# Transposing the probabilities ahead of the second output projection on TensorE

### Which function is being tuned?

```python
H, K = 16, 128
def _cross_attention(q_in, kv_in, wq, bq, wk, bk, wv, bv, wo, bo, bias_k, bias_v):
    b, q_len, _ = q_in.shape
    t = kv_in.shape[1]
    qh = (q_in @ wq + bq).reshape(b, q_len, H, K)
    kh = (kv_in @ wk + bk).reshape(b, t, H, K)
    vh = (kv_in @ wv + bv).reshape(b, t, H, K)
    kh = jnp.concatenate([kh, jnp.broadcast_to(bias_k, (b, 1, H, K))], axis=1)
    vh = jnp.concatenate([vh, jnp.broadcast_to(bias_v, (b, 1, H, K))], axis=1)
    logits = jnp.einsum('bqhk,bthk->bhqt', qh, kh) / jnp.sqrt(jnp.asarray(K, q_in.dtype))
    weights = jax.nn.softmax(logits, axis=-1)
    ctx = jnp.einsum('bhqt,bthk->bqhk', weights, vh).reshape(b, q_len, H * K)
    return ctx @ wo + bo
...
x = res + _cross_attention(h, xf_1, ...)
...
x = res + _cross_attention(h, xf_2, ...)
```

### Which lines change?

In each step TensorE transposes the probabilities of pair t + 1 before, and no longer after, the second half of the output projection of pair t. No other instruction is changed, on any engine, and neither is any wait.

```diff
@@ -1954,10 +1954,10 @@
                 if there(m):
                     two_products("k", m, (3, 4), O0)
                     two_products("q", m, (3, 4), O1)
+                if there(a):
+                    transpose_probs(a)
                 if there(n):
                     project_out(n, 1)
-                if there(a):
-                    transpose_probs(a)
                 if there(g):
                     value_fifth(g)
                     two_products("v", g, (3, 4), R1)
```

### What did one profiled run look like?

How to read it: one execution, slowest core, us unless ns; L and a number is a source line. 1 busy time by engine, 2 the same in 40 slices (tenths; PEclk the granted TensorE clock), 3 DMA queues, 4 the chain that set the end, 5 groups by cost and what they waited for, 6 DMA issues and landing times. The chain is left out here.

```text
span 2187.6 us, 47874 instructions
## 1 busy us (share of the span) xinstructions
PE 2036.0 (93%) x19010; PEld 1703.5 (78%) x19010; DVE 1375.4 (63%) x2958; ACT 930.8 (43%) x2620; POOL 816.7 (37%) x1243
## 2 busy tenths in 40 slices
PE   7799999999997999999999999999999699898875
PEld 6688788787876788888888888888888576676653
DVE  6877869566762564555555564545554348878796
ACT  3344454454542434443444444343434344344432
POOL 1110111010102674655546675554644324233341
PEclk9899999999998999999999999999999899999987
DMA  7010000020002001000032100000010300000000
GB/s 258 4 31 18 24 11 25 29 98 16 7 11 77 21 1 35 7 21 21 2 102 69 64 2 21 21 21 21 1 59 2 97 5 1 19 7 6 6 6 10
DMA packets 65691, 68.54 MB, mean 31 GB/s; under 512 B 16128, under 2 KB 61248, under 8 KB 64576
## 3 DMA queue, kind: packets, MB, share of 16 engines
q1 hardware_dynamic: 65472, 65.49, 9.4%
HBM read 54.99 MB, written 10.49 MB: 30 GB/s over the span
## 5 line engine op out<-in xcount | busy, mean ns | idle before, releaser
L1897 PE MATMUL l2a_ps_y<-l_wo,l2a_oT 128*128 128x256 f32 x1024 | 241.9, 379 | 2.4 <-ACT l2a_oT L1535 2.4
L1897 PEld LDWEIGHTS l2a_ps_y<-l_wo,l2a_oT 128*128 128x128 f32 x1024 | 194.3, 190 | 29.0 <-ACT l2a_oT L1535 2.7
L1564 ACT ACTIVATE l2a_exps<-l2a_ps_s,l2a_shift 128x65 f32<-128x65 f32 x512 | 156.0, 326 | 0.0
L1535 ACT ACTIVATE l2a_oT<-l2a_ps_o 128x512 f32<-128x512 f32 x128 | 69.5, 595 | 188.8 <-PE l2a_ps_o L1882 188.8
L1559 ACT ACTIVATE l2a_fifth_v<-l2a_ps_r 128x256 f32<-128x256 f32 x64 | 24.5, 383 | 269.3 <-PE l2a_ps_r L1789 269.3
L1789 PE MATMUL l2a_ps_o<-l2a_hidden,shared 128*128 128x256 f32 x512 | 133.1, 383 | 2.6 <-POOL l2a_h_half L1386 2.0
L1668 DVE SCALAR_TENSOR_TENSOR l2a_kT<-l2a_ps_o,cols,l2a_second_sum_k 128x256 f32<-128x256 f32 x64 | 31.0, 484 | 165.1 <-PE l2a_ps_o L1789 160.4
L1564 ACT ACTIVATION_READ_ACCUMULATOR l2a_exps<-l2a_ps_s,l2a_shift 128x1 f32 x512 | 112.1, 219 | 0.0
L1789 PEld LDWEIGHTS l2a_ps_o<-l2a_hidden,shared 128*128 128x128 f32 x512 | 96.6, 191 | 16.7 <-issue 2.8
L1789 PE MATMUL l2a_ps_r<-shared,late 128*128 128x256 f32 x384 | 96.6, 388 | 13.9 <-DVE l_fourth_sums L1685 13.6
L2485 DVE TENSOR_TENSOR_SCAN shared<-t_wT,shared 128x256 f32<-128x256 f32 x128 | 103.0, 870 | 0.3
(11 more groups left out here) (315 smaller groups left out, 5555.5 us busy)
## 6 DMA issues: line engine op xcount, KB each, us to landing
f_c_tile<-in_ctx SPq DMA_DIRECT2D x16, 256.0 KB, 3.6
between<-f_final SPq DMA_DIRECT2D x16, 256.0 KB, 2.1
inside<-l2a_res SPq DMA_DIRECT2D x8, 512.0 KB, 3.6
f_x_tile<-in_x SPq DMA_DIRECT2D x8, 256.0 KB, 6.4
shared<-in_l_w SPq DMA_DIRECT2D x2, 1024.0 KB, 10.7
l_mlp_w<-in_l_mlp_w SPq DMA_DIRECT2D x2, 1024.0 KB, 10.2
shared<-in_l_wv SPq DMA_DIRECT2D x1, 2048.0 KB, 16.4
f_x_tile<-between SPq DMA_DIRECT2D x8, 256.0 KB, 2.8
```

Source lines behind the costliest of these rows:

```text
L1535: nc.scalar.activation(oT[u][:].rearrange("d e n t -> d (e n t)"), o_bank[u][:], ACT.Copy).then_inc(o_ready, 1)
L1564: last = nc.scalar.activation(exps[e][:, m, :], score_bank[e][:, m * KEYS:(m + 1) * KEYS], ACT.Exp, bias=shift[e][:, m:m + 1], scale=scale ...
L1897: nc.tensor.matmul(y_bank[r][:, u * DIM:(u + 1) * DIM], oT[u][:, r, h], wo[:, 2 * p + h, :], start=(p == 0 and h == 0 and u == 0), stop=Fa ...
```

### How fast was the old version?

| | |
|---|---|
| time, median of 3 | 2189.39 us (2184.1 to 2189.9) |
| the profiled execution: time, span | 2189.39 us, 2187.6 us |
| mean granted TensorE clock | 0.971 of full speed |
| TensorE (PE) busy | 2036.0 us, 93% |
| TensorE weight load (PEld) busy | 1703.5 us, 78% |
| VectorE (DVE) busy | 1375.4 us, 63% |
| ScalarE (ACT) busy | 930.8 us, 43% |
| GpSimd (POOL) busy | 816.7 us, 37% |
| output projections (L1897) | 1024 matmuls, mean 379 ns |
| transposes of the probabilities (L1864) | 256, median 273 ns |

### Did it help?

The kernel now needs 2.6% more time.

The changed kernel takes 2244.45 us (median of 4, 2243.95 to 2247.66) against 2188.58 us before: the ratio is 1.0262, with a 95% interval of 1.0244 to 1.0280. It is slower by some 56 us. The profiled execution has a span of 2244.9 us, before 2187.6 us.

The account below looks back on a forecast made before the run. The prediction took TensorE as the bound in the wide attentions: 63 steps x 0.8 us (0.76 us delay, 0.06 us refilled pipeline) = 50 us, and 2189.4 + 50 = 2240 us, range 2229 to 2252.

Parts of the forecast that it names:

- any wait is added to the end: In the wide attentions, TensorE is busy in all of the 200 us shown, so whatever makes it wait lengthens the kernel.
- 0.76 us of delay: At the transposes' new place, they would start at about 1207.88 and not 1207.12, waiting for the second half of the probabilities.
- 0.06 us for the refilled pipeline: At the four transposes after a wait: they take 0.66 us, against 0.60 with full queues.
- the one step of the old trace that has no projection in front: The very first step: probabilities end at 735.53, first transpose starts at 735.59, after 0.64 us of idle TensorE.
- 63 such steps: The stage has 64 steps, the last without next probabilities to transpose; 63 times some 0.8 us makes 50 us.
- the VectorE chain hangs on a TensorE result: VectorE's forming of the second half of the probabilities follows key products (3, 4) in PSUM, so it doesn't slip or shrink.
- an earlier copy of the transposed probabilities: The gain of the earlier transposes in each step, claimed to free nothing, as TensorE had no wait there.

### Why was the prediction right, and what it missed?

**What bounds the stage.** The prediction held that TensorE alone sets the pace of the wide attentions, so that any wait is added to the end. So it is: before, it was busy in 200 of 200 us there, and after the change the wait added in a step came back in full in the interval to the next one, 0.80 to 0.82 us in 56 of the 63 intervals. Nothing later in the step took it up, except in the last two steps (below).

**The cause.** The prediction said that TensorE would reach the transposes before their operand is there and would wait for VectorE. That is what costs the 56 us. The second half of the probabilities is formed by VectorE behind the sums of the key products. That chain can begin only 0.66 us before TensorE gets to the new place, it takes 1.36 us, and the hand-over takes 0.06 us: TensorE arrives 0.76 us too early, in each ordinary step. In the trace of the changed kernel the waits of TensorE ahead of the transposes come to 41.9 us in 64 places, against 1.2 us in 3 before. With the probabilities formed earlier, in time in which VectorE sat idle, the same TensorE order takes 2189.88 us, ratio to before 1.0001 (0.9989 to 1.0012). That shows outright that the 56 us are the wait for late probabilities and what follows from it, and that the order of the matmuls has no price of its own that these times could show. The VectorE move alone, in the old order, changes nothing (ratio 0.9995, 0.9978 to 1.0012).

**The size per step.** Forecast 0.76 us of delay and 0.06 us for the refilled pipeline, from one normal step and from the one step of the old trace that has no projection in front. Measured 0.81 us. The trace shows why it is more than the 0.59 us that the wait row has: that row counts only from the end of the matmul before, while the matmuls otherwise overlap (rows of 0.59 us that start 0.43 us apart), and the four transposes after a wait take 0.66 us, in a full queue 0.60 us. So 0.59 + 0.16 + 0.06 us is the price of a step. With one matmul of the projection, 0.43 us, put in front of the transposes, the cost fell to 0.37 us a step and the time to 2217.36 us; with two, 0.86 us, to nothing (2190.55 us).

**The count and the sum.** The prediction took 63 such steps: 63 x 0.81 us = 51.0 us, against 50 us forecast. Measured from the first transpose to the last matmuls of the stage, the change costs 55.3 us; the rest lies in four steps that were not like the others.

**What was missed.** The prediction took all steps to be alike and said that the VectorE chain hangs on a TensorE result and so does not slip. In two steps, those that transpose the fourth pair of heads of each attention, it hangs on GpSimd, which is late there:

```profile
787.43 0.48 DVE L1668 SCALAR_TENSOR_TENSOR l2a_kT<-l2a_ps_o,cols,l2a_second_sum_k 128x256 f32<-128x256 f32 x1 [1.59 <-POOL l2a_second_sum_k L1386]
...
789.02 0.82 PE L1864 MATMUL l2a_ps_s<-ident,l2a_probs 128*128 128x128 f32 x4 [2.00 <-DVE l2a_probs L1625]
789.63 3.45 PE L1897 MATMUL l2a_ps_y<-l_wo,l2a_oT 128*128 128x256 f32 x8
```

TensorE waits 2.00 us instead of 0.59 us, and the projection behind it takes 3.45 us instead of 1.89 us, most of it at half the clock (a granted clock of 0.54 over these 3.45 us). The two intervals there cost 4.0 us in place of 1.6 us, twice: 4.8 us that were in no term (1.41 us of longer wait and 1.56 us of slower matmuls make 3.0 us a step, and the old order had already paid some 0.6 us of it by waits of its own there). GpSimd itself waits 0.53 us there for a query sum of VectorE, which VectorE reaches late, as it first adds up weight blocks and scales the next tokens in this step (779.5 to 784.6 us); that is read from the trace and no run tests it. The old trace had the hint, a wait of 0.28 us ahead of the transposes in just these two steps (at 784.70 and 1288.67 us), where all others after the first had none:

```profile
784.70 0.66 PE L1864 MATMUL l2a_ps_s<-ident,l2a_probs 128*128 128x128 f32 x4 [0.28 <-DVE l2a_probs L1625]
```

The prediction also held that an earlier copy of the transposed probabilities frees nothing, as TensorE had no wait there. In the last two steps it had, as the old trace shows:

```profile
1713.76 1.15 PE L1854 MATMUL l2a_ps_s<-l2a_kT,l2a_qT 128*64 128x65 f32 x32 [0.88 <-DVE l2a_pT L1632]
1722.15 1.16 PE L1882 MATMUL l2a_ps_o<-l2a_pT,l2a_v 64*64 64x64 f32 x64 [0.79 <-DVE l2a_pT L1632]
```

After the change these two waits are gone, while the waits ahead of the transposes are 1.46 and 1.06 us there; together the two steps cost 1.0 us and not 1.6 us. The whole sum is then 51.0 + 4.8 - 0.6 = 55.2 us, against 55.3 us in the trace and 56 us between the medians. So the mechanism and the size per step were right, and the forecast fell some 4 us short of the measured time, about as much as the two long steps added.

### What carries over to other kernels?

When an engine that is always busy works in program order, moving an instruction forward is free only if its operand is ready at the new place; compare the end of the producer's chain with the time at which the engine gets there, and count the difference once for each step. The work that stood in front was cover: it has to be as long as the lateness (here 0.76 us; 0.43 us left 0.37 us of cost, 0.86 us left none in an ordinary step), and more brought nothing. If an earlier place is wanted, move the producer first, into its own idle time; and look for steps in which another engine holds the producer up, for there the same move cost four times as much (3.2 us against 0.81 us).

### What did the runs show of the hardware?

After a wait of 2.00 us TensorE ran at half the clock; after one of 1.56 us in the same step of another order it did not. Busy time by stretch (us, PE, PEld, DVE, ACT, POOL busy, PEclk, DMA share, GB/s) of the changed kernel around the 2.00 us wait that ended at 789.02:

```profile
780.00:789.00 9.00, 6.73 (x30) 5.25 (x29) 7.31 (x16) 3.15 (x14) 7.29 (x11) 1.00 0.00 0
789.00:790.00 1.00, 0.98 (x5) 0.95 (x6) 1.00 (x4) 0.00 (x0) 1.00 (x3) 0.69 0.00 0
790.00:791.00 1.00, 1.00 (x4) 0.75 (x3) 0.95 (x3) 0.00 (x0) 0.44 (x1) 0.50 0.00 0
791.00:792.00 1.00, 1.00 (x4) 0.81 (x3) 0.00 (x0) 0.00 (x0) 0.00 (x0) 0.50 0.00 0
```

The granted clock falls from 1.00 to 0.50, that is from 2.4 to 1.2 GHz, just after TensorE has started again, and is back at 1.00 from 793 us on; the same follows on the 2.00 us wait at 1321 us. The Trainium skill (TensorE: Matmul & The Clock Gate, "What's actually happening") tells of these two levels, set by how busy the engine has been lately; the trace agrees, with 6.73 of 9.00 us busy before the fall. With one matmul of the projection put in front of the transposes, the waits in the same two steps were 1.56 and 1.57 us, and the clock stayed:

```profile
787.00:788.00 1.00, 1.00 (x7) 0.87 (x6) 1.00 (x3) 0.00 (x0) 0.60 (x1) 1.00 0.00 0
788.00:791.00 3.00, 3.00 (x75) 2.50 (x77) 1.22 (x5) 0.38 (x1) 1.93 (x3) 1.00 0.02 5
```

So each of the two waits of 2.00 us was followed by matmuls that took 1.6 us longer, while with the 59 waits of 0.59 us the clock stayed at 1.00. No run was made on the clock by itself, so which part of the sparse work before the fall brought it about stays open.
